# The second cross-attention of a decoder: where VectorE reads the flag of its exact path, and two orders around it

**Trace summary.** The page is one execution under the profiler, slowest core; times in us unless marked ns, Lnnn a source line. Parts: engine busy times, 40 slices in busy tenths (PEclk is TensorE's granted clock), DMA queues, the critical chain, the costliest instruction groups (busy, mean ns, idle before and its releaser), DMA issues. The chain is left out here.

```text
span 3217.1 us, 76929 instructions
## 1 busy us (share of the span) xinstructions
PE 2449.4 (76%) x26169; PEld 1533.2 (48%) x26169; DVE 2525.8 (79%) x11106; ACT 1753.7 (55%) x4872; POOL 2102.2 (65%) x2550
## 2 busy tenths in 40 slices
PE   5666766676679998899889996666666666654898
PEld 2333333333346665677656664444444444433676
DVE  7999999999837677677646665888888888895676
ACT  3444444444336664455456664777777777753444
POOL 5777777777635555455545553888888888866465
PEclk8878778778769998899979997888889888875899
DMA  2000000000001111000010000000000000001000
GB/s 63 8 8 9 8 8 8 8 8 8 6 21 29 29 29 40 4 7 7 10 46 21 21 21 19 9 13 13 13 11 13 14 13 12 12 9 31 4 10 14
DMA packets 88206, 51.63 MB, mean 16 GB/s; under 512 B 15890, under 2 KB 83108, under 8 KB 87716
## 3 DMA queue, kind: packets, MB, share of 16 engines
q1 hardware_dynamic: 87716, 45.89, 4.9%
HBM read 33.25 MB, written 12.60 MB: 14 GB/s over the span
## 5 line engine op out<-in xcount | busy, mean ns | idle before, releaser
L457 POOL TENSOR_SCALAR L_attn_keep<-L_attn_s,L_attn_top 128x128 f32<-128x128 f32 x512 | 298.7, 601 | 229.6 <-DVE L_attn_top L873 229.6
L2105 POOL TENSOR_TENSOR L_ffn_hid_lo<-L_ffn_hid,L_ffn_hid_hi 128x512 fp32r<-128x512 f32 x216 | 278.8, 1291 | 240.2 <-ACT L_ffn_hid_hi L2182 240.0
L1286 POOL TENSOR_SCALAR L_xattn_keep<-L_xattn_s,L_xattn_cut 128x128 f32<-128x128 f32 x512 | 299.1, 602 | 157.6 <-DVEq L1639 156.8
L612 PE MATMUL bank<-ident,L_attn_p 128*128 128x128 f32 x1024 | 182.5, 307 | 212.3 <-POOL L_attn_p L461 212.2
L873 DVE MAX8 L_attn_top<-L_attn_work 128x8 f32<-128x128 f32 x1536 | 331.3, 277 | 0.0
L612 PEld LDWEIGHTS bank<-ident,L_attn_p 128*128 128x128 f32 x1024 | 134.5, 156 | 354.9 <-POOL L_attn_p L461 344.3
L1400 PE MATMUL bank<-ident,L_xattn_p 128*128 128x128 f32 x512 | 98.7, 324 | 234.3 <-POOL L_xattn_p L1291 233.9
L882 DVE MATCH_REPLACE8 L_attn_work<-L_attn_top,L_attn_work 128x128 f32<-128x128 f32 x1024 | 270.4, 274 | 0.0
L2242 DVE TENSOR_TENSOR L_ffn_prod<-L_ffn_silu,bank 128x512 f32<-128x512 f32 x216 | 148.3, 686 | 147.4 <-PE bank L2120 134.3
L2192 ACT ACTIVATE L_ffn_silu<-bank 128x512 f32<-128x512 f32 x216 | 129.1, 598 | 233.8 <-PE bank L2120 231.9
L766 ACT ACTIVATE L_attn_s<-bank 128x512 f32<-128x512 f32 x128 | 76.4, 597 | 262.7 <-PE bank L597 262.5
(11 more groups left out here) (339 smaller groups left out, 8118.3 us busy)
## 6 DMA issues: line engine op xcount, KB each, us to landing
x_after<-L_attn_x_new SPq DMA_DIRECT2D x64, 64.0 KB, 1.5
L_xattn_x_tok<-x_after SPq DMA_DIRECT2D x64, 64.0 KB, 1.9
L_xattn_kv_tok<-in_ctx_dram SPq DMA_DIRECT2D x64, 64.0 KB, 1.9
L_xattn_x_res<-x_after SPq DMA_DIRECT2D x64, 64.0 KB, 1.8
x_after<-L_xattn_x_new SPq DMA_DIRECT2D x64, 64.0 KB, 1.5
L_ffn_x_all<-x_after SPq DMA_DIRECT2D x16, 256.0 KB, 4.5
L_attn_x_tok<-in_x_dram SPq DMA_DIRECT2D x32, 64.0 KB, 1.9
L_attn_x_res<-in_x_dram SPq DMA_DIRECT2D x32, 64.0 KB, 1.8
```

Of the source, the lines that this page charges most:

```text
L457: op = pool.tensor_scalar(keep[:, h, :], s_sb[:, j, h, :], least, None, ALU.is_ge)
L612: mm = pe.transpose(PT[j % 2][:, P * h:P * h + P], p_sb[:, j, h, :], c.ident[:])
L1286: op = pool.tensor_scalar(keep[:, h, :], s_sb[:, b.par, j, h, :], cut[:, j, h:h + 1], None, ALU.is_ge)
L2105: pool.tensor_tensor(hid_lo[:, n % 2, :], hid[:, n % 2, :], hid_hi[:, n % 2, :].bitcast(F32), ALU.subtract).then_inc(hid_lo_ready, 1)
```

**Timings so far.**

- time, median of 3 (lowest to highest): 3211.73 us (3210.09 to 3225.99)
- the profiled execution, its time / its span: 3218.79 us / 3217.1 us
- busy share of the span: PE, DVE, ACT, POOL: 76%, 79%, 55%, 65%
- 128x128 `keep` of this stage on POOL, 512 times: 299.1 us busy, 157.6 us idle before, 156.8 of it until VectorE's queue signalled (line 1639)

**Computes.**

```python
def _topk_attention(Q, K, V, topk):                # topk = 64, 16 heads of 8, 32 batches
    scores = jnp.einsum('bhqd,bhkd->bhqk', Q, K) / jnp.sqrt(d)
    topk_scores, topk_idx = jax.lax.top_k(scores, topk)
    probs = jax.nn.softmax(topk_scores, axis=-1)
    sel = gather(V, topk_idx)
    return jnp.einsum('bhqk,bhqkd->bhqd', probs, sel)
...
x = _layernorm(x + _L1_xattn_ref(x, ctx_1024, ctx_1024, ...), axis=-1)
```

**Change tried.** VectorE's step runs `settle` behind the second group of MAX8 where it ran ahead of it, and `apply` (step 3) directly ahead of `settle` where it ran ahead of the MATCH_REPLACEs; `statistics` (step 2) stays behind both. TensorE runs `count_oks` ahead of `transpose_p` where it ran behind it. GpSimd runs `inverse_std` (step 2) between `keep` and the product where it ran behind the product.

```diff
@@ gpsimd
-                def keep_top(b, j):
+                def keep_top(b, j, normed=None):
                     if not b.within(NB):
+                        if normed:
+                            inverse_std(normed)
                         return
...
                     op.then_inc(keep_ready, 1)
+                    if normed:
+                        inverse_std(normed)
                     wait(pool, exp_done, b, NQ, j + 1)
...
-                        keep_top(*quad(t, q, -1))
-                        if q == 2 and prev2.within(NB):
-                            inverse_std(prev2)
+                        keep_top(*quad(t, q, -1), prev2 if q == 2 and prev2.within(NB) else None)
@@ tensor
+                        count_oks(*quad(t, q, -1))
                         transpose_p(*quad(t, q, -2))
-                        count_oks(*quad(t, q, -1))
@@ vector, step
-                    if q == 3 and prev2.within(NB):
-                        apply(prev2)
                     if has_now:
                         rest = []
                         for h in range(QH):
...
                     if has_soon:
                         dve.tensor_reduce(neg_max[:, n, :], s_sb[:, after.par, n, :, :], AX.X, ALU.max, negate=True)\
                             .then_inc(max_ready, 1)
-                    if has_last:
-                        settle(before, j)
                     if has_now:
                         for h in range(QH):
                             dve.wait_ge(chain, rest[h])
                             listed[0] = own(dve.max(near[:, q % 2, h, 9:17], y[:, h, :]))
+                    if q == 3 and prev2.within(NB):
+                        apply(prev2)
+                    if has_last:
+                        settle(before, j)
                     if q == 2 and prev2.within(NB):
                         statistics(prev2)
```

**Estimate beforehand.** The prediction took a loop between VectorE and GpSimd to bound the stage, with VectorE close behind. A later cut, likeliest 0.7 us per batch times 32, added 22 us, giving 3234 us, range 3190 to 3255.

**Outcome.** The edit saved 1.6% of the run time.

The kernel with the change took 3166.28 us (median of 4, 3163.55 to 3167.31), the kernel before 3214.73 us beside it: a ratio of 0.9838, interval 0.9818 to 0.9857, so 48 us less. In the profiled execution the span is 3161.8 us for 3217.1. Busy times hardly moved on VectorE and GpSimd (DVE 2510.6 us for 2525.8, POOL 2102.3 for 2102.2): there the time came out of waits. TensorE's fell by 26 us (PE 2423.8 for 2449.4).

A forecast was written before the change was run, and what follows sets the result against it.

The forecast's parts named there:

- the pace is set by a loop: Whole stage: a loop between VectorE and GpSimd bounds it, 22.3 us from cut to statistics, then VectorE's step 3.
- a longer wait before the statistics: VectorE, before its statistics: time saved before the count only lengthens the wait for the output projection, 21.5 us in 22 batches.
- nothing else in the loop gets shorter: Loop from cut to statistics: no other part shortens, so the time saved before the count brings no gain.
- the later cut: VectorE's step 3: cut set behind four MAX8 of 0.87 us together, costing 0.4 to 1.0 us per batch, likeliest 0.7.
- an instruction or two: VectorE's queue: if it gets this far ahead of the engine, the flag's load is partly hidden; no separate size.
- The 21.9 us for the count: VectorE's wait for TensorE's count behind transposes, in 98 steps: plainly removed by the change, 29 us over 128 steps.
- The way to the other side: VectorE: load and branch vanish beneath MAX8s, VectorE sets the pace; saves up to 29 plus 58 us, ending at 3125 us.

**Why the prediction was wrong.**

Forecast was 3234 us, slower; measured were 3166 us, 1.6% faster.

What held: the pace is set by a loop, from VectorE's cut in step 3 through GpSimd (keep, product, key blocks, spread), TensorE's scores and ScalarE's copies to the output projection, on which VectorE's statistics (of the layer norm) wait, and back through VectorE's step 3. GpSimd's part of it, 13.2 us from the first keep to the last key block, is the same to 0.01 us before and after, and time that VectorE saved elsewhere did turn into a longer wait before the statistics, 50.0 us in 24 batches for 21.5 in 22.

What failed is the step "nothing else in the loop gets shorter". The loop's part on TensorE got 0.99 us shorter in the mean of the batches, from 4.04 to 3.05 us between GpSimd's last key block and ScalarE's copy of the values. The prediction took TensorE's durations there as fixed: in the batch shown 1.92 us for the unscramble (the matmuls that bring the spread heads of an output back together) and 1.83 us for the scores. They were those of the lower clock: TensorE had been idle for 4.4 us just before, and the stretch behind was granted 0.55. With the change it is granted 1.00, and the same matmuls take 1.08 and 1.12 us. That is the main cause of the outcome, and it is shown twice: idle matmuls that keep TensorE busy in that gap make the kernel before 1.0% faster (3189.21 us beside 3224.67) with nothing else changed; and the changed kernel with only its apply put in the old place has the slow stretch again (unscramble 1.94 us at 0.50) and keeps 0.4% (3210.88 us beside 3224.67), but 1.5% once idle matmuls fill its gaps (3166.73 us beside 3219.42).

How the change came to keep the clock up lies in a part of it that the prediction treated as neutral, the apply of 0.4 us that moved behind the MAX8s. TensorE waits for it at the end of its step 3, before it reuses a bank (31.9 us in 24 batches, no such row before). That makes its own work of steps 0 and 1 later: the picks (128 small matmuls that lay out a projection by heads), its last work but for a count ahead of step 1's transposes of `p`, end 10.8 us behind the cut for 8.5 before, and 8.5 again with the apply put back, while the transposes start 12.2 us behind the cut in all three, when GpSimd delivers. So the gap ahead of them shrinks, in the batch shown to 1.68 us with a count in it, for 4.5. The slow stretch did not vanish; it moved to steps 3 and 0, where in the batch shown 7.7 us were granted 0.56 and where the loop runs through VectorE and GpSimd.

The second term that came out otherwise is the later cut: expected were plus 0.7 us a batch, measured is the stretch from the statistics to the cut at 5.81 us for 6.18, 0.37 us less. VectorE's queue runs ahead of the engine. In the batch shown GpSimd starts its keep at 2308.26, the very moment at which the apply starts on VectorE, and before the last MAX8 has ended at 2308.33; so the flag had been read and the cut signalled while the MAX8s ran. The cut comes 1.37 us behind the start of the reduction for the maximum instead of 1.00, but the 0.4 us of the apply are no longer in front of it. The prediction had allowed "an instruction or two", which would hide a part. The Trainium skill ("Advanced Engine Details and Errata", Engine Queue Depths) gives VectorE's queue eight entries; the trace agrees as far as the apply and the end of a MAX8 were still ahead when the cut was signalled; how many entries there are no run here shows.

The 21.9 us for the count, whose end the prediction called plain, went only where the count had stood behind the transposes, in step 1; as TensorE's work came later, 19.3 us arose in steps 0 and 2 instead. Without the early count they would be 49.0 us, as the changed kernel with the old order on TensorE has them.

The way to the other side that the prediction named, load and branch vanishing beneath the MAX8s, did happen in its first half: the 44.1 us in 98 steps left no row. But they were not worth the 58 us that they make over 128 steps, as VectorE did not set the pace: the changed kernel with the flag's load put back lost 0.3% (3179.22 us beside 3224.67, 0.9867 for 0.9838), with the count put back 0.3% as well (3180.54 us). VectorE's freed time without the clock's gain is the kernel with the apply put back: 0.4% by the times, and in its trace 29.13 us a batch for 29.17 before, so that the batches got nothing from it; where the 0.4% lie is not shown. The clock alone is 1.0% (28.33 us a batch), and there VectorE's waits for the statistics are down to 6.1 us in 700, so that VectorE limits what more could come. The two together give the 1.6% (27.73 us a batch): a shorter loop is worth its full length only if the engine next to it has room, and that room is what the moved flag and count provide between them; put back one at a time they cost little.

Left open: why the clock falls where it does in the kernel after, at 2305.5 to 2313.2, when no idle time of TensorE in that batch ahead of it is longer than 1.63 us; nothing was run on that. It seems to cost no time there: the kernel with the apply put back and idle matmuls is granted 0.93 in the mean from 2000 to 2700 us, the kernel after 0.86, and their batches take 27.72 and 27.73 us. The place of the inverse deviation on GpSimd was not undone by itself. It lies in step 2, ahead of a wait of GpSimd for the cut in step 3 (2.24 us in the batch shown), and so off the loop as far as the rows tell.

**What to carry to other kernels.**

A duration on a loop is not a constant of the instruction: before a TensorE duration is used in a sum, look at the granted clock of that stretch and at how long the engine sat idle ahead of it, since a change that only shifts work in time can move the slow stretch onto the path or off it. When a loop through other engines sets the pace, ask of each moved instruction who waits for it, even when the instruction is short and its place looks neutral. And a cheap test of such a suspicion is to fill the gap with matmuls whose result nothing reads.

**What the runs showed of the hardware.**

- In a batch of the run with the apply put back, TensorE's clock was low behind breaks that are no single long one: 1.66 us idle, a count of 0.19 us, 1.78 us idle, and the 4.0 us from 2312.1 on were granted 0.50.
- During the idle time itself the record still shows 1.00 (2312.0 to 2316.4 in the kernel before); the 0.55 appears in the busy stretch behind it (2317.1 to 2320.8), and there the cost has to be looked for.
- VectorE's register load, branch and signal, which cost 0.45 us a step when MAX8s stood behind them (44.1 us in 98 steps), cost nothing visible when the MAX8s stood in front (no such row in the kernel after).
